# Layer 2 attention: the keys' exponential taken in eight chunks, and one query result copied earlier

### What is the reference?

```python
qkv = jnp.einsum('oc,bcl->bol', W_qkv, xc)
q, k, v = jnp.split(qkv, 3, axis=1)
...
q = jax.nn.softmax(q, axis=2) * scale
k = jax.nn.softmax(k, axis=3)
context = jnp.einsum('bhcj,bhdj->bhcd', k, v)
out = jnp.einsum('bhcd,bhdi->bhci', context, q)
...
out = jnp.einsum('oc,bcl->bol', W_out, out) + b_out[None, :, None]
```

### What does the change do?

`key_exp(j)` takes the exponential of one chunk and leaves its sum in a column of the new tile `KS`. Chunk 0 is taken ahead of the loop, chunk g+1 at the start of ScalarE's step g, and TensorE's transposes of chunk g wait for that chunk. VectorE no longer takes the reciprocal at the start of the batch; behind `take_q(NCH - 1)` it adds the eight sums and takes the reciprocal. `take_q(NCH - 3)`, chunk 5, now stands ahead of `scale_q(NCH - 1)`, chunk 7.

```diff
+        KS = sb("KS", [P, NCH])
...
-                    pe.wait_ge(k_exp, b + 1)
+                    pe.wait_ge(k_exp, b * NCH + g + 1)
                     pe.wait_ge(kt_out, b * NCH + g + 1)
                     for t in range(4):
                         ins = nc.tensor.transpose(PS[:, KT_BANK, t * P:(t + 1) * P],
...
+                def key_exp(j):
+                    nc.scalar.activation(c(j, K), c(j, K), ACT.Exp, bias=KV[:, 0:1],
+                                         accum_out=KS[:, j:j + 1]).then_inc(k_exp, 1)
+
                 act.wait_ge(k_top, b + 1)
-                nc.scalar.activation(K[:, :], K[:, :], ACT.Exp, bias=KV[:, 0:1],
-                                     accum_out=KV[:, 1:2]).then_inc(k_exp, 1)
+                key_exp(0)
                 for g in range(NCH):
+                    if g + 1 < NCH:
+                        key_exp(g + 1)
                     act.wait_ge(kt_mm, b * NCH + g + 1)
...
             for b in range(NB):
-                dve.wait_ge(k_exp, b + 1)
-                nc.vector.reciprocal(KV[:, 2:3], KV[:, 1:2]).then_inc(k_rec, 1)
-
                 def scale_q(g):
...
                     if g >= 1:
                         scale_q(g - 1)
+                take_q(NCH - 3)
                 scale_q(NCH - 1)
-                take_q(NCH - 3)
                 take_q(NCH - 2)
                 take_q(NCH - 1)
+                dve.wait_ge(k_exp, (b + 1) * NCH)
+                nc.vector.tensor_reduce(KV[:, 1:2], KS[:, :], AX_X, ALU.add).then_inc(k_sum, 1)
+                dve.wait_ge(k_sum, b + 1)
+                nc.vector.reciprocal(KV[:, 2:3], KV[:, 1:2]).then_inc(k_rec, 1)
                 dve.wait_ge(c_mm, (b + 1) * NCH)
                 dve.wait_ge(k_rec, b + 1)
```

More of the change, by code:

```diff
@@ L1463, in layer2_attn @@
         k_mm, k_out, k_max, k_top = sem("k_mm"), sem("k_out"), sem("k_max"), sem("k_top")
-        k_exp, k_rec = sem("k_exp"), sem("k_rec")
+        k_exp, k_sum, k_rec = sem("k_exp"), sem("k_sum"), sem("k_rec")
         qv_mm, q_max, q_sub, q_exp = sem("qv_mm"), sem("q_max"), sem("q_sub"), sem("q_exp")
```

### What did one profiled run look like?

How to read it: one execution, slowest core, us unless ns; L and a number is a source line. 1 busy time by engine, 2 the same in 40 slices (tenths; PEclk the granted TensorE clock), 3 DMA queues, 4 the chain that set the end, 5 groups by cost and what they waited for, 6 DMA issues and landing times. The chain is left out here.

```text
span 6701.3 us, 66930 instructions
## 1 busy us (share of the span) xinstructions
PE 4852.0 (72%) x17476; PEld 1925.5 (29%) x17540; DVE 5194.0 (78%) x4692; ACT 3587.3 (54%) x6165; POOL 4140.5 (62%) x2211
## 2 busy tenths in 40 slices
PE   6666656666667566666666665678889999999987
PEld 2221112221112121111221111244554543344435
DVE  7999996999997899997899998545565651289952
ACT  5666656665665666655666665454662036522252
POOL 4998882988883888984698896124014640067720
PEclk8887778887888888777888887888989999999998
DMA  5777773777772777774577775100000000000006
GB/s 153 183 178 174 180 178 99 182 182 176 181 174 81 198 181 180 180 178 115 149 183 180 184 184 135 69 1 6 0 6 1 1 9 0 0 1 0 0 2 252
DMA packets 218748, 756.54 MB, mean 113 GB/s; under 512 B 32656, under 2 KB 33168, under 8 KB 211472
## 3 DMA queue, kind: packets, MB, share of 16 engines
q1 hardware_dynamic: 218128, 752.40, 43.8%
q10 hardware_dynamic: 256, 0.07, 0.0%
HBM read 632.67 MB, written 67.11 MB: 104 GB/s over the span
## 5 line engine op out<-in xcount | busy, mean ns | idle before, releaser
L933 POOL TENSOR_TENSOR l_R<-l_R 128x1024 f32<-128x1024 f32 x1024 | 2392.9, 2356 | 343.1 <-DMA l_R<-l_du 300.4
L1043 DVE TENSOR_TENSOR_SCAN l_PS<-l_PS,l_HL,l_R 128x1024 f32<-128x1024 f32 x896 | 2107.5, 2352 | 203.5 <-ACT l_PS L749 127.8
L398 PE MATMUL l_PS<-l_S,l_SEL 96*128 96x512 bf16 x2048 | 761.2, 461 | 1389.6 <-ACT l_HL L762 1239.6
L749 ACT ACTIVATE l_PS<-l_PS,l_A 128x512 f32<-128x512 f32 x2048 | 1268.6, 658 | 890.5 <-PE l_PS L398 890.5
L1049 DVE TENSOR_TENSOR l_R<-l_PS,l_R 128x1024 f32<-128x1024 f32 x896 | 1097.5, 1225 | 30.9
L398 PEld LDWEIGHTS l_PS<-l_S,l_SEL 96*128 96x128 bf16 x2048 | 139.0, 104 | 2184.4 <-ACT l_HL L762 1916.4
L428 PE MATMUL l_PS<-l_R,l_W 128*32 128x512 f32 x4096 | 611.5, 724 | 20.0 <-DVE l_R L1049 20.0
L369 PE MATMUL l_PS<-l_R,l_W 128*128 128x512 f32 x1024 | 583.2, 699 | 12.3 <-ACT l_MID L737 9.6
L2163 POOL TENSOR_TENSOR l3a_H<-l3a_SQ 128x512 f32<-128x512 f32 x128 | 273.7, 2138 | 461.4 <-DVE l3a_SQ L2263 461.4
L762 ACT COPY l_HL<-l_PS 128x1 f32<-128x1 f32 x896 | 144.3, 161 | 462.8 <-DVE l_R L1049 460.8
L937 POOL TENSOR_TENSOR l_R<-l_R 128x1024 f32<-128x1024 f32 x128 | 301.0, 2352 | 99.5 <-ACT l_HL L762 99.1
(11 more groups left out here) (361 smaller groups left out, 8488.3 us busy)
## 6 DMA issues: line engine op xcount, KB each, us to landing
l_R<-l_du SPq DMA_DIRECT2D x1024, 512.0 KB, 6.4
l_du<-l_R SPq DMA_DIRECT2D x64, 512.0 KB, 2.8
l_R<-l_u SPq DMA_DIRECT2D x56, 512.0 KB, 9.7
l3f_XN<-w SPq DMA_DIRECT2D x26, 1024.0 KB, 13.6
l_R<-xT SPq DMA_DIRECT2D x8, 2048.0 KB, 7.9
l_u<-l_R SPq DMA_DIRECT2D x32, 512.0 KB, 4.9
l_S<-l_HI SPq DMA_DIRECT2D x256, 64.0 KB, 2.3
l_S<-l_MID SPq DMA_DIRECT2D x256, 64.0 KB, 5.5
```

Source lines behind the costliest of these rows:

```text
L398: nc.tensor.matmul(PS[:, 2 * (n % 2) + h, :], SEL[0:96, r * P:(r + 1) * P], S[:, k % 2, q, h * CH:(h + 1) * CH], start=True, stop=True).th ...
L749: ins = nc.scalar.activation(bank, bank, ACT.Exp, scale=A[:, k * NG + g:k * NG + g + 1])
L933: nc.gpsimd.tensor_tensor(DBU[n % BRING], DUB[n % DRING], BB[k % 2], ALU.mult).then_inc(dbu_up, 1)
L1043: nc.vector.tensor_tensor_scan(to[:, ::turn], h[:, ::turn], DBU[n % BRING][:, ::turn], HL[:, k * NG + g:k * NG + g + 1], ALU.mult, ALU.add ...
```

### What were the times without the change?

| | |
|---|---|
| median of 3 runs | 6684.24 us (6679.99 to 6692.49) |
| profiled execution, its own time | 6703.2 us |
| its span in the trace | 6701.3 us |
| TensorE, VectorE, ScalarE, GpSimd busy | 72%, 78%, 54%, 62% of the span |
| keys' exponential L1587, first and last start | 4764.8 us and 4936.9 us |
| L1587, one instruction (128x4096) | 3692 ns, x4 |

### What was predicted before the run?

TensorE and VectorE were taken as almost never idle inside the loop, with the loss at its two ends. 5.1 + 1.9 + 0.3 = 7.3 us per batch, 29 us for four, gave 6655 us, range 6644 to 6669.

### What happened to the run time?

The edit hardly moved the run time (-0.36%).

The changed kernel takes 6665.63 us (median of 7 runs, 6661.09 to 6674.82). Beside it, in runs on the same chips, the kernel before took 6688.92 us (median of 7, 6679.99 to 6699.78). The ratio is 0.9964 with a 95% interval of 0.9954 to 0.9974: 23 us faster (17 to 31). The forecast was 29 us faster, and 6665.63 us lies in its range of 6644 to 6669 us.

What follows compares the result with a forecast made beforehand.

Steps and rivals of the forecast that it cites:

- about 1.9 us at the end of its loop: End of each batch's loop: query result 5 copied earlier, ending some 2.1 us sooner, starts the last context about 1.9 us sooner.
- 0.3 us for a quicker clock there: End of each batch's loop: a quicker TensorE clock may add up to 1 us; counted as 0.3 us per batch.
- the two mechanisms: Start of batch: first exponential chunk releases TensorE earlier and at the quick rate; loop end: earlier copy shortens TensorE's 4.14 us idle.
- 5.1 us sooner: Start of each batch: the product of chunk 1 ends near 4824.0 instead of 4829.1, and the loop follows it.
- The added exponentials were hidden: ScalarE's loop: seven added exponentials of about 0.75 us fit idle times of 0.69 and about 0.4 us per step.
- The rival in which the exponentials lengthen each step: ScalarE's loop: seven steps each 1.2 us longer, 8.4 us against 7.3 saved, about 6689 us; chance of slower 0.03.

### Why was the prediction right, and what it left out?

The prediction was a gain of 29 us, made of 5.1 us at the start of each of the four batches, about 1.9 us at the end of its loop and 0.3 us for a quicker clock there. The measured gain is 23 us (ratio 0.9964, 0.9954 to 0.9974). The direction and the two mechanisms were right; the end of the loop was sized too small, and a loss in the stage behind was not foreseen.

**The main cause is TensorE's start in each batch.** With the chunked exponential alone the kernel was 23.6 us faster (ratio 0.996, 0.9946 to 0.9974), and the attention stretch fell from 233.5 to 212.9 us. TensorE waited 3.63 us for the whole exponential of 128x4096 and now waits 0.64 us for the first chunk. The second gain is the clock: behind the long wait the next product took 3.62 us at a granted clock of 0.50 (the level of 1.2 GHz), behind the short one 1.89 us at 1.00 (2.4 GHz). The prediction's step "5.1 us sooner" came out in three of the four batches: from the start of the exponential to the end of chunk 1's product it is 3.23 us, and it was 8.36. In the first batch, where TensorE had waited only 2.76 us, 4.6 us were gained. With four unused products filling the wait, and no dependence changed, the same span was 6.23 us, so the clock is 2.13 of the 5.1 us, some two fifths. The whole kernel was 12 us faster with that edit (ratio 0.9982, 0.9973 to 0.9992).

The Trainium skill, in "TensorE: Matmul & The Clock Gate", Part 1 on the HAM clock gate, says that the default is the throttled state and that activity releases it, with 1.2 and 2.4 GHz as the two levels. The trace agrees, with a granted clock of 0.50 behind the 3.63 us wait and of 1.00 when the wait was filled.

**That VectorE was freed from its wait is not the cause.** With the exponential whole and only the reciprocal moved to the end of the loop, the kernel took 6691.15 us beside 6691.95 (ratio 0.9997, 0.9988 to 1.0007): VectorE's wait only moved, to 6.40 us in front of chunk 1's product.

**The added exponentials were hidden, as forecast.** Each took 0.71 us and its accumulator read 0.19 us; they filled ScalarE's wait of 0.69 us before it copies the transposed keys, and these copies stayed 3.53 us apart, as in the kernel before. The rival in which the exponentials lengthen each step and make the kernel slower is refuted by that distance.

**The end of the loop gained more than forecast.** Taking the copy of query result 5 ahead of query scaling 7 cut TensorE's wait from 4.14 to 2.01 us, as forecast. From the last query and value product to the output product it is 11.51 us in the third batch (4874.79 to 4886.30), where the second batch before took 14.51 (4847.88 to 4862.39): 3.0 us gained, against the 2.2 forecast. In the second and fourth batches it is 10.91 us, 3.6 us gained, because behind the shorter wait the clock did not fall: the context took 1.06 us in place of 1.91. In the first batch only 1.3 us was gained, as part of the context had run at the full clock there before. The term that was sized too small is the quicker clock, counted with 0.3 us per batch. So the attention stretch gained 31.7 us, 7.9 per batch instead of 7.3.

**The step that was missing is the stage behind it.** The prediction took for granted that the rest of the kernel keeps its length. Layer 2's feed-forward part, unchanged, went from 543.4 to 551.1 us in both traces of the changed kernel. After the same wait of 2.56 us for GpSimd, the same products ran at a granted clock of 0.66 in place of 1.00 (a group of eight small ones took 1.72 us in place of 0.95). 31.7 - 7.7 = 24.0 us is left, which agrees with the measured 23 us. Six other traces, of the kernel before and of edited kernels, have 542.7 to 543.6 us there, among them one of the changed kernel with eight unused copies that made the attention 0.9 us longer; that one took 6656.43 us, beside 6667.99 for the changed kernel on the same chip. The intervals of their ratios to the kernel before overlap, so the return of the 7.6 us is shown by the traces (551.1 and 543.5 us), not by the whole times. The loss is thus tied to how the feed-forward part begins, not to its work. That the sum still came near the forecast is in part luck: the attention gained 2.5 us more than forecast, which met a part of the 7.7 us lost behind it.

The Trainium skill, in "TensorE: Matmul & The Clock Gate", Part 1 on the HAM clock gate, says that the gate watches activity on a schedule that does not start with the kernel, and that the same kernel can meet it differently from run to run. That the same instructions can meet either clock is what these traces show, from one kernel to another; from run to run they do not show it, since both traces of the changed kernel have 551.1 us.

**So the earlier copy was worth almost nothing on top of the chunks.** It took 11.1 us from the attention stretch (212.9 to 201.8) and the feed-forward part gave back 7.6 (543.5 to 551.1). In whole times the chunks alone and the full change cannot be told apart: ratios 0.996 and 0.9964, with intervals that overlap. Put alone into the kernel before, the same reordering made it 16 us faster (ratio 0.9975, 0.9965 to 0.9986), more than the 8 to 12 us expected, since the clock then stayed up behind one 3.63 us wait, and partly behind another, that were themselves unchanged; 4.1 of the 16.6 us that its attention stretch gained came there.

Still open: what TensorE's clock answers to in the 0.9 us between the two patterns of the feed-forward part. The length of the idle time before the part does not decide it alone, since TensorE idled 9.64 us there both in the changed kernel (551.1 us) and with the chunked exponential alone (543.5 us). No run separated the moment of the start from what TensorE did before it.

### What carries over to other kernels?

Where a long instruction on one engine makes TensorE idle and then slow, cutting it so that the first piece releases TensorE can pay twice, as here: by the earlier start and by the clock. The pieces cost nothing where the engine has a wait of their size in each step, as ScalarE had here: read both from the timeline, the wait and the length of the same product after it and in the loop. To learn how much of such a gain is clock, fill the wait with unused products, and compare the same span at that place, because the clock can change elsewhere too. After a change that moves TensorE's idle times by microseconds, compare the untouched stages too, because a gain in one can be lost to the clock in the next: here 7.6 of 11.1 us.

### What did the runs show of the hardware?

- The same wait of TensorE was followed by either clock: behind 3.63 us, the same product took 3.62 us in the kernel before and 1.89 us in one batch with the earlier copy alone; behind 2.56 us, a group of eight small products took 0.95 or 1.72 us; behind 2.01 us, in the changed kernel, the same context took 1.06 us in two batches and 1.77 and 1.92 us in the others.
- Adding 2.77 us of unused VectorE copies, 0.9 us of which showed, shortened the next stage by 7.6 us.
- VectorE's copy of 128x512 f32 took 0.35 us from SBUF to SBUF (eight in 2.77 us) and 0.68 us from PSUM to SBUF.
